# A pair-interaction kernel: extra passes planned per unit, and eight groups a tile folded across partitions by DMA

### What is the reference?

```python
rows, cols = np.triu_indices(32, k=1)
p = feat_emb[:, rows, :]
q = feat_emb[:, cols, :]
pij = jnp.einsum('bpe,dpe,bpd->bp', p, kernel, q)
y = pij @ W.T + b            # W is 256 x 496
```

### What was edited?

Every round and every part of y now has a slot at a single unit, found by a small planner (`plan`): an item is ready some units after its group starts (12 for a group folded by GpSimd, 7 for an "in" group, 16 for a halved pair, 5 for a part of y), and slots are three units apart, or two where two or more items wait. The first half of an item stands ahead of its unit, the second half behind the next one.

In four pairs of groups a tile, (4, 5), (9, 10), (16, 17) and (21, 22), the GpSimd fold is followed by a DMA, issued by GpSimd, that adds 64 partitions of the folded group onto the other 64 (`accum_op=ALU.add`, 64 partitions of 8 KB). The columns of the pair kernel, the selector and the layout of `x_quads` are reordered so that the two partition halves hold halves of the same sums. The two groups of such a pair then share one round: the first group's 64 partitions are one half of it, the second group's the other. The exception is the first tile's first pair that falls before group 12, which has ordinary rounds.

`products` (a ring of three groups) and `folds` (a ring of four) become `firsts` (a ring of seven groups) and `seconds` (a ring of three); the fold adds `seconds` onto `firsts` in place. `DMA_GROUPS` and `POOL_UNITS` are empty here, so the code for them has no effect.

```diff
+HALVED = ((4, 5), (9, 10), (16, 17), (21, 22))
+LAG = {"pool": 12, "in": 7, "dma": 14, "halved": 16, "bank": 6, "y": 5}
+HASTE = {"pool": 8, "in": 1, "dma": 6, "halved": 6, "y": 16}
+SPACING, CROWD = 3, 2
...
+        ready = [w for w in waiting if w[0] <= now and (w[3][0] == "y" or now >= free)]
+        if now - last < (SPACING if len(ready) < CROWD else 2) or not ready:
+            continue
+        best = min(ready, key=lambda w: (w[1], w[2:]))
...
-        products = sb("products", [128, PRODUCT_RING, GROUP, 2, COLS])
-        folds = sb("folds", [128, FOLD_RING, 2, 2 * COLS])
+        firsts = sb("firsts", [128, FIRST_RING, 2, 2 * COLS])
+        seconds = sb("seconds", [128, SECOND_RING, 2, 2 * COLS])
...
+            def halved_sums(t, pair, h):
+
+                nonlocal rounds
+                if h == 0:
+                    if rounds:
+                        pe.wait_ge(rounds_summed, rounds)
+                    wait_bank(t, pair[0])
+                    wait_dma_add(pe, t, pair[0])
+                    sum_rows(t, pair[0], 0, slice(0, 64), 0, True).then_inc(sums_half_done, 1)
                     rounds += 1
+                else:
+                    pe.wait_ge(sums_half_done, rounds)
+                    wait_dma_add(pe, t, pair[1])
+                    sum_rows(t, pair[1], 0, slice(64, 128), 64, False).then_inc(rounds_summed, 1)
...
-                    if which[0] < 0 or which[1] is None:
-                        two_units(t, g, 0, None, 0)
-                    else:
-                        two_units(t, g, 0, partial(half_sums, *which, 0), rounds % 2)
-                    if which[0] >= 0 and which[1] is not None and not folded(*which):
-                        two_units(t, g, 2, partial(half_sums, *which, 1), rounds % 2)
-                    elif part[0] >= 0 and len(part) == 3:
-                        two_units(t, g, 2, partial(half_y, *part), parts % 2)
-                    else:
-                        two_units(t, g, 2, None, 0)
-
+                    for i in range(GROUP):
+                        if (t, GROUP * g + i) == (0, min(SLOTS)):
+                            pe.wait_ge(consts_landed, 32)
+                        begun = beside(t, g, i)
+                        for what in begun[:1]:
+                            what(0)
+                        half_terms(t, g, i, 1, False)
+                        half_terms(t, g, i, 0, True)
+                        for what in open_halves:
+                            what(1)
+                        for what in begun[1:]:
+                            begun[0](1)
+                            what(0)
+                        open_halves = begun[-1:]
...
         @block.gpsimd
         def _(pool):
-            for f, (t, g) in enumerate(FOLD_ORDER):
-                if f >= FOLD_RING:
-                    pool.wait_ge(groups_summed, summed(*FOLD_ORDER[f - FOLD_RING]))
-                pool.wait_ge(products_ready, N * t + GROUP * (g + 1))
-                z = products[:, (G * t + g) % PRODUCT_RING].rearrange("p (r c) h b -> p r c (h b)", c=2)
-                nc.gpsimd.tensor_tensor(folds[:, f % FOLD_RING], z[:, :, 0, :], z[:, :, 1, :], ALU.add).then_inc(folds_ready, 1)
+            def dma_add(t, g, to, what):
+
+                n = DMA_ADDS.index((t, g))
+                if n >= DMA_RING:
+                    pool.wait_ge(dma_adds_landed[n % DMA_RING], 16 * (n // DMA_RING))
+                pool.dma_start(to, what, accum_op=ALU.add).then_inc(dma_adds_landed[n % DMA_RING], 16)
...
+                    wait_products(pool, t, g)
+                    first = firsts[:, (G * t + g) % FIRST_RING].rearrange("p r b -> p (r b)")
+                    second = seconds[:, (G * t + g) % SECOND_RING].rearrange("p r b -> p (r b)")
+                    if how_folded(t, g) == "dma":
+                        dma_add(t, g, first, second)
+                    else:
+                        nc.gpsimd.tensor_tensor(first, first, second, ALU.add).then_inc(folds_ready, 1)
+                    if halved(t, g):
+                        to = 64 * HALF_OF[g]
+                        wait_second_added(pool, t, g)
+                        dma_add(t, g, first[to:to + 64], first[64 - to:128 - to])
```

More of the change, by code:

```diff
@@ L69, with plan @@
-FOLD_AT = {tg: f for f, tg in enumerate(FOLD_ORDER)}
+FIRST_DMA = (0, 12)
+DMA_GROUPS = ()
+HALVED = ((4, 5), (9, 10), (16, 17), (21, 22))
+POOL_UNITS = ()
+LAG = {"pool": 12, "in": 7, "dma": 14, "halved": 16, "bank": 6, "y": 5}
+HASTE = {"pool": 8, "in": 1, "dma": 6, "halved": 6, "y": 16}
+SPACING, CROWD = 3, 2
+LAST_UNFOLDED = (29, 30)
+HALF_OF = {g: h for pair in HALVED for h, g in enumerate(pair)}
+def plan():
+    waiting, placed, rounds, last, free = [], {}, {}, -SPACING, 0
+    for now in range(7 * N):
+        t, at = divmod(now, N)
+        if at % GROUP == 0:
+            g = at // GROUP
+            kind = "in" if GROUPS[g][0] == "in" else "halved" if g in HALF_OF else "dma" if g in DMA_GROUPS else "pool"
+            due = now + LAG[kind]
+            if kind == "in":
+                waiting += [(due, due + HASTE[kind], t, ("sum", g, c)) for c in range(2)]
+            elif kind != "halved":
+                waiting.append((due, due + HASTE[kind], t, ("sum", g, 0)))
+            elif HALF_OF[g]:
+                waiting.append((due, due + HASTE[kind], t, ("halved", *next(pair for pair in HALVED if g in pair))))
+        ready = [w for w in waiting if w[0] <= now and (w[3][0] == "y" or now >= free)]
+        if now - last < (SPACING if len(ready) < CROWD else 2) or not ready:
+            continue
+        best = min(ready, key=lambda w: (w[1], w[2:]))
+        waiting.remove(best)
+        last, (_, _, of, item) = now, best
+        placed[of, item] = now - N * of
+        if item[0] == "y":
+            continue
+        done = rounds.setdefault(of, [])
+        done += [item[1:]] if item[0] == "halved" else [item[1:2]] if item[2] == 0 else []
+        groups = sum(map(len, done))
+        if (groups % BANK_GROUPS == 0 or groups == G) and (item[0] == "halved" or GROUPS[item[1]][0] != "in" or item[2] == 1):
+            free = now + LAG["bank"]
+            k = -(-groups // BANK_GROUPS) - 1
+            for o, b in [(0, k)] if k < BANKS - 1 else [(0, k)] + [(1, b) for b in range(BANKS)]:
+                due = now + LAG["y"] + SPACING * 2 * (o * (b + 1))
+                waiting.append((due, due + HASTE["y"], of, ("y", o, b)))
+    return dict(sorted((at, item) for (of, item), at in placed.items() if of == 4))
@@ new lines, with tail @@
+SLOTS = plan()
+ROUNDS = [item[1:] if item[0] == "halved" else item[1:2] for item in SLOTS.values() if item[0] != "y"]
+SUM_ORDER = list(dict.fromkeys(g for groups in ROUNDS for g in groups))
+BANK_ENDS = [max(at for at, item in SLOTS.items() if item[0] != "y" and item[1] in SUM_ORDER[BANK_GROUPS * k:BANK_GROUPS * k + BANK_GROUPS])
+             for k in range(BANKS)]
+Y_ENDS = [max(at for at, item in SLOTS.items() if item[:2] == ("y", o)) for o in range(2)]
+def tail(t, g):
+    return t == TILES - 1 and all(at >= N - 1 for at, item in SLOTS.items()
+                                  if item[0] != "y" and g in (item[1:] if item[0] == "halved" else item[1:2]))
@@ new lines, in how_folded, with halved, by_pool, rounds_of @@
+def how_folded(t, g):
+    if GROUPS[g][0] == "in" or t == TILES - 1 and g in LAST_UNFOLDED:
+        return None
+    return "dma" if g in DMA_GROUPS and not tail(t, g) and (t, g) > FIRST_DMA else "pool"
+def halved(t, g):
+    return g in HALF_OF and not tail(t, g) and (t, next(pair for pair in HALVED if g in pair)[0]) > FIRST_DMA
+def by_pool(g, i):
+    return (g, i) in POOL_UNITS
+def rounds_of(t):
+    out = []
+    for groups in ROUNDS:
+        if len(groups) == 2 and not halved(t, groups[0]):
+            out += [groups[:1], groups[1:]]
+        elif GROUPS[groups[0]][0] == "quad" and not how_folded(t, groups[0]):
+            out += [groups, groups]
+        else:
+            out.append(groups)
+    return out
@@ L72, in summed, with units_by @@
+ALL_ROUNDS = [(t, groups) for t in range(TILES) for groups in rounds_of(t)]
+POOL_FOLDS = [(t, g) for t in range(TILES) for g in range(G) if how_folded(t, g) == "pool"]
+DMA_ADDS = [(t, g) for t in range(TILES) for g in range(G) if how_folded(t, g) == "dma" or halved(t, g)]
 def summed(t, g):
-    return G * t + SUM_ORDER.index(g) + 1
+    return max(r for r, (of, groups) in enumerate(ALL_ROUNDS) if of == t and g in groups) + 1
+def units_by(pool, t, g, i):
+    mine = [(h, j) for h in range(G) for j in range(GROUP) if by_pool(h, j) == pool]
+    return len(mine) * t + sum(unit <= (g, i) for unit in mine)
@@ L94, in selectors @@
     for t in range(4):
-        sel[32 * t:32 * t + 32, 0, 28 + t] = 1
+        for h in range(2):
+            sel[64 * h + 16 * t:64 * h + 16 * t + 16, 0, 28 + t] = 1
     for t in range(2):
@@ L119, in stationary @@
                 w = 4 * a + 2 * pr + h
```

(150 more changed lines are left out.)

152 lines of the change are left out of this document (80 added, 72 removed).

### Where does the old version spend its time?

How to read it: one execution, slowest core, us unless ns; L and a number is a source line. 1 busy time by engine, 2 the same in 40 slices (tenths; PEclk the granted TensorE clock), 3 DMA queues, 4 the chain that set the end, 5 groups by cost and what they waited for, 6 DMA issues and landing times.

```text
span 607.4 us, 22199 instructions
## 1 busy us (share of the span) xinstructions
PE 597.1 (98%) x10576; PEld 287.4 (47%) x10576; DVE 568.6 (94%) x496; ACT 16.2 (3%) x25; POOL 503.1 (83%) x114
## 2 busy tenths in 40 slices
PE   6999999999999999999999999999999999999997
PEld 1344444455455454445545545444445545444551
DVE  4999999999999999999999999999999899999982
ACT  0001000000000000000000000000000000000001
POOL 1979699889995979979999569996999677999680
PEclk9999999999999999999999999999999999999999
DMA  8994600163206150044310633006340245000000
GB/s 336 419 417 171 244 2 2 53 262 107 71 20 218 38 217 2 3 168 173 103 49 19 228 114 132 2 2 244 112 134 21 63 166 175 2 2 3 3 2 36
DMA packets 13482, 68.89 MB, mean 113 GB/s; under 512 B 1616, under 2 KB 1744, under 8 KB 11344
## 3 DMA queue, kind: packets, MB, share of 16 engines
q1 hardware_dynamic: 10368, 56.63, 25.8%
q10 hardware_dynamic: 3024, 10.84, 4.5%
HBM read 65.37 MB, written 2.10 MB: 111 GB/s over the span
## 4 chain that ended last, share of the span: by engine, by line
PE 98%; DMA 1%; ACT 1%; issue 0%; ACTq 0%
PE terms L247 78%; PE sums L277 16%; PE y_ps L315 4%; DMA k_sb<-in_k 1%; PE terms L344 0%; ACT L419 0%; ACT pair_sums L419 0%; PE y_ps L344 0%; ACT y_sb L423 0%; ACT products L423 0%; ACTq L425 0%; ACTq L422 0%; ACTq L418 0%
## 5 line engine op out<-in xcount | busy, mean ns | idle before, releaser
L247 PE MATMUL terms<-x_sb,k_sb 64*32 64x512 f32 x7936 | 588.0, 594 | 5.6 <-DMA k_sb<-in_k 5.4
L408 POOL TENSOR_TENSOR folds<-products 128x2048 f32<-128x2048 f32 x110 | 502.9, 4596 | 87.6 <-DVE products L398 86.8
L398 DVE TENSOR_TENSOR products<-terms,quad_x 128x1024 f32<-128x1024 f32 x448 | 514.5, 1215 | 26.2 <-PE terms L247 25.3
L247 PEld LDWEIGHTS terms<-x_sb,k_sb 64*32 64x32 f32 x7936 | 211.8, 106 | 234.0 <-issue 82.2
L277 PE MATMUL sums<-folds,sel_sb 64*32 64x512 f32 x1752 | 227.4, 589 | 0.5 <-ACT pair_sums L419 0.5
L277 PEld LDWEIGHTS sums<-folds,sel_sb 64*32 64x32 f32 x1752 | 55.9, 107 | 55.4 <-issue 29.8
L398 DVE TENSOR_TENSOR products<-terms,inner_x 128x1024 f32<-128x1024 f32 x48 | 55.5, 1217 | 1.6 <-PE terms L247 1.6
L315 PE MATMUL y_ps<-pair_sums,wt_sb 64*32 64x512 f32 x432 | 56.1, 589 | 0.0
L277 PE MATMUL sums<-products,sel_sb 64*32 64x512 f32 (+1 forms) x416 | 51.3, 589 | 0.0
L419 ACT COPY pair_sums<-sums 128x512 f32<-128x512 f32 x16 | 9.4, 586 | 451.9 <-PE sums L277 451.9
L277 PEld LDWEIGHTS sums<-products,sel_sb 64*32 64x32 f32 (+1 forms) x416 | 13.5, 107 | 12.4 <-issue 5.1
(11 more groups left out here) (1 smaller groups left out, 0.1 us busy)
## 6 DMA issues: line engine op xcount, KB each, us to landing
inner_x<-in_x_in SPq DMA_DIRECT2D x12, 2048.0 KB, 9.0
x_sb<-in_x SPq DMA_DIRECT2D x32, 512.0 KB, 9.2
quad_x<-in_x_quads SPq DMA_DIRECT2D x28, 512.0 KB, 4.0
k_sb<-in_k ACTq DMA_DIRECT2D x1, 1792.0 KB, 37.1
out_y<-y_sb ACTq DMA_DIRECT2D x7, 256.0 KB, 3.2
k_sb<-in_k ACTq DMA_DIRECT2D x1, 1536.0 KB, 30.7
k_sb<-in_k ACTq DMA_DIRECT2D x1, 1280.0 KB, 26.2
k_sb<-in_k ACTq DMA_DIRECT2D x4, 256.0 KB, 18.3
```

The costliest lines, as they stand in the source:

```text
L247: mm = pe.matmul(terms[n % TERM_RING][32 * q:32 * q + 32, h, :], k_sb[64 * h:64 * h + 64, at + 32 * q:at + 32 * q + 32], x_sb[64 * h:64 * ...
L398: nc.vector.tensor_tensor(products[:, (G * t + g) % PRODUCT_RING, i], terms[n % TERM_RING][:, :, :], xi, ALU.mult).then_inc(products_ready, 1)
L408: nc.gpsimd.tensor_tensor(folds[:, f % FOLD_RING], z[:, :, 0, :], z[:, :, 1, :], ALU.add).then_inc(folds_ready, 1)
```

### What were the times without the change?

| | before |
|---|---|
| median of 3 runs | 608.75 us (608.69 to 609.08) |
| the profiled execution, its time | 609.27 us |
| the profiled execution, its span | 607.4 us |
| TensorE matmul (PE) busy | 597.1 us (98%) |
| VectorE (DVE) busy | 568.6 us (94%) |
| GpSimd (POOL) busy | 503.1 us (83%) |
| ScalarE (ACT) busy | 16.2 us (3%) |
| TensorE weight load (PEld) busy | 287.4 us (47%) |
| granted TensorE clock | 1.00 |
| DMA, mean over the span | 113 GB/s |

### Did it help?

Slower: a run takes 6.8% more time than it did.

The change makes the kernel slower: 651.95 us (median of 4 runs, 646.45 to 656.6) against 608.91 us beside it (608.69 to 609.16). The ratio is 1.0677, 95% interval 1.0606 to 1.0747; it is less than that of the medians, as the longest of the four runs counts as disturbed and is left out of it. The profiled execution took 646.45 us, its span is 644.5 us and its mean granted clock 0.973.

What follows compares the result with a forecast made beforehand. TensorE and VectorE were taken to bound the kernel by turns, with VectorE the limit after the change. From 608.75 us, minus 17 gained, plus 2.5 for late pairs, came about 594 us, range 587 to 604 us.

Steps and rivals of the forecast that it cites:

- 2 to 3 us for late pairs: Charge in the sum for GpSimd falling behind, so that the last pairs may be late for their rounds; 2.5 us used.
- a lag of some 5 us over the groups 12 to 22: With no "in" group between them, four DMA issues there were to put GpSimd some 5 us behind.
- the estimate of 1 to 1.5 us: Estimated GpSimd time per DMA issue, eight a tile, to fit in the 13 us left beside 129 us of folds.
- A slot every third unit: Even slots were to let three buffers keep VectorE fed, making it the limit and allowing about 21 us at most.
- gain of 17 us: Gain taken between 14 us, if TensorE bounds everywhere, and about 21 us at most, if VectorE becomes the limit.
- 1.14 us a unit: VectorE's pace left alone, from 9.14/8 or 6.87/6; 141.6 us a tile.
- 147 us a tile for TensorE's limit: A tile's 166 blocks at the steady rate of 169 blocks in 150 us, with TensorE busy throughout.
- the 14 us that four rounds fewer were to give: 162 blocks a tile in place of 166: 2.4% off some 585 us of steady work, if TensorE bounds everywhere.
- The way to a slower kernel: Slow DMA adds of 512 KB or their issues delay shared rounds and folds: 30 us or more on 591; slower 0.11.
- folds that come late for `seconds`: Second half of the slower case: slow adds or issues delay folds for `seconds`, which VectorE needs three groups later.
- The named 622 us: Forecast time of the slower case: 30 us or more on 591, about 622 us.
- The chance of 0.11: Chance given to the kernel becoming slower, against faster 0.86 and within 0.2% 0.03.

### Why was the prediction wrong?

The prediction was 594 us, in a range of 587 to 604; the kernel took 651.95 us against 608.91 us before.

**The main cause: adds that land after TensorE asks for them.** TensorE runs its queue in order. The round that two groups share stands at a fixed place in it, and when the DMA add of a group hasn't landed, all the multiplications behind it wait. In the trace after the change that happened nine times, 31.1 us in all, and VectorE stood in nine gaps of 43.4 us together, more than the 37.1 us by which the span grew. Asking for the shared rounds four units (4.5 us) later, and changing nothing else but what the planner then moved, brought 651.95 down to 616.84 us; taking the adds and shared rounds out left 615.75 us. So 35 to 36 us of the slowdown of 43 are this.

**The step that failed.** The prediction charged 2 to 3 us for late pairs, and it came to them from GpSimd's own time alone: the folds, the issues of the adds, and a lag of some 5 us over the groups 12 to 22. For the transfer itself the sum had no term, and none for the loads that run beside it. The late pairs were those right ahead of an "in" group (one that GpSimd doesn't fold), whose second add runs while SyncE loads 3 to 3.5 MB. The DMA engines were full then (share 1.00), and the nine adds that TensorE waited for took 10.3 to 13.2 us, where the quickest took 5.1. With the loads of inner_x cut to an eighth, and nothing else changed, the time fell from 651.95 to 620.13 us and the waits from 31.1 to 12.5 us. With the pairs moved away from the loads every add landed within 7.4 us.

**GpSimd's lag was forecast rightly, and it matters.** With an add to issue, GpSimd came to its next fold 1.2 us later, inside the estimate of 1 to 1.5 us, and at the fold of group 22 it was 3.5 to 3.7 us behind, with one more issue to come. It took that from the time that the transfer had: 6.2 to 6.3 us from issue to TensorE's asking at the pair (21, 22), against 10.0 to 11.0 us at (4, 5) and (9, 10), where GpSimd was on time. An add of 5.6 us still came in time, as in the last tile, behind which nothing is loaded; adds of 10.3 to 12.2 us didn't, and the three waits at (21, 22) are 15.9 of the 31.1 us. By an estimate from these rows, up to 3.5 us of each of the three are the lag, some 10 us in all, but no run removed the lag alone. At the six other waits the loads sufficed without it. With the pairs moved so that six adds fall between the groups 12 and 22, the lag alone was enough: it grew to 6 us, the adds of the pair (19, 20) came 2.0 to 4.3 us late although they took no more than 7.4 us, and the kernel took 639.59 us.

**The clock, left out of the sum.** After five of the nine waits (2.97, 3.13, 4.07, 5.88 and 5.99 us) the first matmuls took 1.08 us or more in place of 0.6, at a granted clock of 0.50, and VectorE's gap was 1.8 to 2.3 us longer than the wait. After the other four (1.86 to 2.63 us) the clock stayed at 1.00 and the gap was 0.4 to 0.7 us longer. By an estimate from these, the clock cost VectorE some 1.5 us five times, 8 us. The length of a wait alone doesn't tell which it will be: with the loads of inner_x cut, the granted clock was 0.56 over the 3.7 us behind a wait of 1.88 us.

**"A slot every third unit" was taken for what the plan does.** The prediction's gain of 17 us rested on rounds (the sums over partitions) and parts of y (the dense layer) spread evenly over the units, which are TensorE's work for one PSUM buffer each. That would keep VectorE at its own pace, which was nearly right: 1.14 us a unit was read from the lengths of merged rows, and in stretches without a late add the units start 1.132 us apart. But the planner sets items two units apart whenever two of them wait, and there two units start 2.57 to 2.96 us apart, against 2.26 that VectorE needs. With neither pairs nor adds the new plan costs 6.4 us (615.75 against 609.34 us) where it could have gained. The old code let a round begin with the row half that the last one ended with; the new one always begins with the same half, and waits for the round before. The old order, put back, gave 4.1 us (611.68 us). With the late adds mostly cured, forbidding the two-unit spacing brought 616.84 down to 602.16 us.

**A bound that was none.** The prediction took 147 us a tile for TensorE's limit, since TensorE is busy throughout a stretch with 18.0 matmul records a microsecond (2704 in 150 us). With the even spacing it did 18.7 (936 in 50 us), with VectorE busy all the time. So the stretch before doesn't show the limit of TensorE, and the 14 us that four rounds fewer were to give if TensorE bounds everywhere have no basis in it.

**What was right.** Fewer and evenly spread rounds together do make this kernel faster: with later shared rounds and the even spacing it took 602.16 us, ratio 0.9885 (0.9861 to 0.9909). That this lies in the stated range of 587 to 604 us is no hit, as it is another kernel. Its trace shows more than the 8 us that are missing to 594: the late adds still cost VectorE three gaps of 7.9 us together, and it waits 4.6 us for the second round of an "in" group.

**The way to a slower kernel** that the prediction named was the right one in its first half: slow adds, under 16 shared rounds at about 2 us each. It was nine waits of 3.5 us on average in place of 16 of 2 us, which comes to nearly the same, 31.1 against 32 us. The second half, folds that come late for `seconds`, isn't in the trace: VectorE waits for no fold. The named 622 us were 30 too few, as VectorE's gaps were 12.3 us longer than TensorE's waits and as the gain of 17 us, kept in the sum, mostly didn't come. The chance of 0.11 was too low: ahead of an "in" group a transfer had 10 to 11 us, or 6.3 where GpSimd was behind; the quickest add takes 5.1 of them, and the prediction had no number for the slow ones.

### What carries over to other kernels?

When an in-order engine waits for a transfer at a fixed place of its queue, budget the transfer by its time amid whatever else is moving then, not by its quickest: look at the DMA share of the stretch in which it will run. Subtract from the time that it has what the issuing engine is behind at that point. Late transfers can cost more than their waits: here 31.1 us of waits became 43.4 us of gaps, as the clock fell and the engine that sets the pace had no slack to make up the loss. And where two engines are within some per cent of each other, as here, look at the closest spacing in the schedule and not only at the mean: here slots two units apart in place of three cost 14.7 us.

### What did the runs show of the hardware?

- A DMA add of 64 partitions by 8 KB within SBUF landed in 5.1 to 7.4 us in the run with the pairs away from the bulk loads, and in up to 13.2 us among them in the kernel after. Its record on GpSimd is 0.82 us; folds behind one took 4.85 us in place of 4.6.
- The loads suffered too: inner_x (2 MB) took 13.7 us (median) beside the adds, and 9.0 us before.
- In the kernel after, TensorE's granted clock fell to 0.50 (1.2 GHz) around the waits of 2.97 to 5.99 us and stayed at 1.00 behind those of 1.86 to 2.63 us. With the loads of inner_x cut it was 0.56 (mean of 3.7 us) behind a wait of 1.88 us; and behind one of 3.87 us the first matmuls took 0.63 us, with a mean clock of 0.62 over the 4.5 us from there.
- On the half clock TensorE put 40 matmul records into 4.2 us, about half of the 76 of the steady stretch, though its busy share reads 98% there: the share doesn't tell the rate.
